# One and a half weight pieces of the last matmul multiplied as fp32 instead of as split halves

**Profiler page.** One profiled execution on the slowest core, in us unless ns is written; L12 is line 12 of the kernel. 1 busy time (PEld: TensorE's weight loads), 2 busy tenths in 40 slices (PEclk: granted clock), 3 DMA queues, 4 the chain that ended last, 5 costly groups with the idle time before them and its releaser, 6 DMA issues.

```text
span 297.0 us, 2983 instructions; the slowest of 8 cores (295.9 to 297.5 us)
## 1 busy us (share of the span) xinstructions
PE 248.2 (84%) x1093; PEld 172.8 (58%) x1093; DVE 221.1 (74%) x207; ACT 204.1 (69%) x209; POOL 12.0 (4%) x31
## 2 busy tenths in 40 slices
PE   0006997699979999899997999979998879898994
PEld 0003443247758888678884787857855545556773
DVE  1334471469878987979678787886967999879995
ACT  2365844216788995968877759776686685869971
POOL 8300000021000000000000000000000000000000
PEclk9999999989999999999999999999999999999999
DMA  7999999999999999999999999999999999999941
GB/s 187 294 333 337 351 331 345 332 346 342 336 341 341 327 349 330 339 337 344 327 346 343 335 348 334 348 341 314 334 348 345 343 312 328 329 352 339 349 163 35
DMA packets 13718, 95.45 MB, mean 321 GB/s; under 512 B 1720, under 2 KB 1864, under 8 KB 2312
## 3 DMA queue, kind: packets, MB, share of 16 engines
q1 hardware_dynamic: 13488, 95.23, 95.2%
q10 hardware_dynamic: 152, 0.02, 0.0%
q0 software_dynamic: 64, 0.01, 0.0%
HBM read 95.00 MB, written 0.26 MB: 321 GB/s over the span
## 4 chain that ended last, share of the span: by engine, by line
DMA 38%; PE 31%; DVE 18%; ACT 10%; issue 2%; SPq 0%; DVEq 0%; ACTq 0%
DMA raw<-ctx_pieces 13%; DMA raw<-ow_pieces 13%; DVE w L629 13%; DMA raw<-qkv_pieces 12%; PE ps L927 11%; PE ps L932 6%; ACT w L353 5%; PE ps L959 5%; ACT ctx_space L335 2%; PE ps L854 2%; PE ps L840 2%; PE ps L846 1%; DVE aw L636 1%; PE ps L895 1%; ACT xn L485 1%
## 5 line engine op out<-in xcount | busy, mean ns | idle before, releaser
L629 DVE TENSOR_TENSOR w<-raw,w 128x2048 fp32r<-128x2048 f32 (+1 forms) x72 | 159.5, 2229 | 29.1 <-ACT w L353 28.7
L353 ACT ACTIVATE w<-raw 128x2048 fp32r<-128x2048 f32 (+1 forms) x72 | 133.7, 1867 | 28.5 <-DMA raw<-qkv_pieces 17.0
L927 PE MATMUL ps<-w,xT 128*128 128x512 f32 x256 | 66.3, 400 | 0.0
L959 PE MATMUL ps<-w,xT 128*128 128x512 f32 x192 | 51.9, 406 | 8.3 <-DVE w L629 6.6
L927 PEld LDWEIGHTS ps<-w,xT 128*128 128x128 f32 x256 | 48.6, 195 | 9.6 <-issue 0.9
L959 PEld LDWEIGHTS ps<-w,xT 128*128 128x128 f32 x192 | 33.8, 188 | 21.6 <-DVE w L629 12.6
L959 PE MATMUL ps<-w,att 128*128 128x512 f32 x120 | 33.0, 410 | 6.7 <-DVE w L629 6.3
L932 PE MATMUL ps<-w,xT 128*128 128x512 f32 x128 | 35.9, 402 | 0.4
L335 ACT ACTIVATE ctx_space<-raw,quant,inv_s 128x2048 uint8<-128x2048 f32 x8 | 16.8, 2098 | 25.7 <-DMA raw<-ctx_pieces 22.6
L959 PEld LDWEIGHTS ps<-w,att 128*128 128x128 f32 x120 | 21.0, 188 | 19.5 <-DVE w L629 12.5
L932 PEld LDWEIGHTS ps<-w,xT 128*128 128x128 f32 x128 | 24.1, 195 | 8.0 <-DVE w L629 3.7
(11 more groups left out here) (141 smaller groups left out, 194.7 us busy)
## 6 DMA issues: line engine op xcount, KB each, us to landing
raw<-qkv_pieces SPq DMA_DIRECT2D x48, 1024.0 KB, 17.0
raw<-ctx_pieces SPq DMA_DIRECT2D x16, 1024.0 KB, 17.3
raw<-ow_pieces SPq DMA_DIRECT2D x16, 1024.0 KB, 12.1
raw<-base_pieces SPq DMA_DIRECT2D x8, 1024.0 KB, 12.4
ctx_space<-aw_pieces SPq DMA_DIRECT2D x2, 544.0 KB, 8.0
x<-x_in SPq DMA_DIRECT2D x1, 1024.0 KB, 7.2
ctx_space<-expert_b_in SPq DMA_DIRECT2D x1, 512.0 KB, 9.3
out<-x SPq DMA_DIRECT2D x1, 128.0 KB, 2.3
```

Of the source, the lines that this page charges most:

```text
L353: act.activation(w[:, i % SLOTS, 0, part], raw[:, slot, part], ACT.Copy).then_inc(w_hi_ready, 1)
L629: dve.tensor_tensor(w[:, i % SLOTS, 1, part], raw[:, slot, part], w[:, i % SLOTS, 0, part].bitcast(fp32), ALU.subtract).then_inc(w_ready, 1)
L927: pe.matmul(rows, lhs(j * KP + k, part), w[:, slot, 0, columns(k)], start=j == 0 and k == 0 and part == 0, stop=False)
L959: ins = pe.matmul(ps[:, BANK[s, c], :], lhs(j * KP + k), w[:, i % SLOTS, part, columns(k)], start=opens and k == 0, stop=closes and k == K ...
```

**Starting point.**

- time, median of 3 runs: 298.96 us (298.9 to 299.34)
- profiled execution, span of core 0, the slowest: 297.5 us (cores 295.9 to 297.5)
- PE (TensorE matmul) busy: 248.2 us, 84%
- DVE (VectorE) busy: 221.1 us, 74%
- ACT (ScalarE) busy: 204.1 us, 69%
- granted TensorE clock, core 0: 1.000

**Computes.**

```python
x = x + xattn(layernorm(x), ctx_4096)          # fake-quantised x1 @ x2
x = x + attn(layernorm(x))                     # qkv, softmax, @ attn_ow + attn_ob
xf = layernorm(x)
probs = softmax(xf @ W_router.T)
topk_probs, topk_idx = top_k(probs, 2)         # normalised, combine = their one-hots
h = einsum('nd,erd->ner', xf, A) * combine
x = x + xf @ W_base.T + b_base + einsum('ner,eor->no', h, B) * 2.0
```

**Patch.** Piece `b,0,3` (`UNSPLIT`) and the second half of piece `b,1,3` (`LAST`) are no longer split. ScalarE copies the last four 64-token activation blocks in fp32 to `x32`, and TensorE multiplies them with the raw slot in fp32: four matmuls of 128x64 by 128x512 for the first, two for the second. They accumulate into the rows 0 to 63. For these pieces the high pass ahead is gone; the first half of `b,1,3` gets its two passes at the very end, and the fp32 matmuls of its second half run ahead of the low pass of `b,1,2`.

```diff
--- before.py
+++ after.py
@@ -65,6 +65,10 @@
 HALVED = AT["o", CH - 1, 2], AT["o", CH - 1, 3], AT["b", OUT_CH - 1, 2], AT["b", OUT_CH - 1, 3]
 HURRY = {i: n for n, i in enumerate(HALVED)}
 HALVES = (slice(0, PIECE // 2), slice(PIECE // 2, PIECE))
+
+
+UNSPLIT = AT["b", 0, PIECES - 1]
+LAST = AT["b", OUT_CH - 1, PIECES - 1]
 MOMENTS_LATE = (2, 2, 4)
@@ -161,6 +165,8 @@
         route_max, top2_sum, top2_inv = (routing[:, 7 * EXPERTS + n:7 * EXPERTS + n + 1] for n in range(3))
         h_parts = work[:, 6, 0:2 * AW]
+        x32 = work[:, 5, 0:KP * NQ].rearrange("p (k t) -> p k t", k=KP)
+
         ps = ctx.enter_context(nc.psum_tensor("ps", [P, 8, COLS], fp32))
         KT_BANK, QT_BANK, SCORES, PROBST, ATT = 3, 4, 5, 6, 7
@@ -189,6 +195,7 @@
         ctx_summed, sums_added, x1_ready = sem("ctx_summed"), sem("sums_added"), sem("x1_ready")
         normalised, own_normalised, own_normalised_late = sem("normalised"), sem("own_normalised"), sem("own_normalised_late")
         xn_turned, xT_hi_ready, xT_ready = sem("xn_turned"), sem("xT_hi_ready"), sem("xT_ready")
+        x32_ready = sem("x32_ready")
         extra_hi_ready, extra_ready, lora_done = sem("extra_hi_ready"), sem("extra_ready"), sem("lora_done")
         w_hi_ready, w_ready, w_used = sem("w_hi_ready"), sem("w_ready"), sem("w_used")
         k_stored, k_turned, kT_ready = sem("k_stored"), sem("k_turned"), sem("kT_ready")
@@ -229,6 +236,10 @@
         def weight_ring(i):
             return ring(CTX_PIECES + i)
+        def splits(i):
+
+            return i + 1 - (i > UNSPLIT)
+
         def extra_parts(n):
             if n == AW_PIECES:
@@ -341,6 +352,12 @@
                 act.wait_ge(w_used, i - SLOTS + 1)
                 act.wait_ge(raw_in[slot], count)
                 act.activation(w[:, i % SLOTS, 0, HALVES[0]], raw[:, slot, HALVES[0]], ACT.Copy).then_inc(half_hi_ready, 1)
+
+            def keep_fp32():
+
+                act.wait_ge(xT_ready, 4 + CH)
+                act.activation(x32, ps[:, OWN_TURN[CH - 1], 0:4 * NQ].rearrange("p (k t) -> p k t", k=4), ACT.Copy)\
+                   .then_inc(x32_ready, 1)
             def split(i):
@@ -521,7 +538,8 @@
                 if i == SPLIT_HW_AT:
                     act.wait_ge(hw_turned, 1)
                     act.activation(hwT[:, 0, :], ps[:, HW_BANK, 0:NQ], ACT.Copy).then_inc(hwT_ready, 1)
-                split(i)
+                if i not in (UNSPLIT, LAST):
+                    split(i)
                 for step, g in after.get(i, ()):
                     step(g)
                 if i == first_b - 1:
@@ -536,6 +554,7 @@
                         own_high(n)
                 if i == first_b:
                     split_extra(AW_PIECES)
+                    keep_fp32()
                 if i == first_b + 1:
                     store_h_parts()
                 if i == first_b + 3:
@@ -625,7 +644,7 @@
                 slot, _ = weight_ring(i)
                 part = HALVES[1] if i in HURRY else slice(0, PIECE)
-                dve.wait_ge(w_hi_ready, i + 1)
+                dve.wait_ge(w_hi_ready, splits(i))
                 dve.tensor_tensor(w[:, i % SLOTS, 1, part], raw[:, slot, part], w[:, i % SLOTS, 0, part].bitcast(fp32),
                                   ALU.subtract).then_inc(w_ready, 1)
@@ -868,10 +888,12 @@
             def halves(i):
-                whole = (w_hi_ready, i + 1), (w_ready, i + 1)
+                whole = (w_hi_ready, splits(i)), (w_ready, splits(i))
                 if i not in HURRY:
                     return ((range(KP), *whole),)
                 first = (half_hi_ready, HURRY[i] + 1), (half_ready, HURRY[i] + 1)
+                if i == LAST:
+                    return ((range(KP // 2), *first),)
                 return (range(KP // 2), *first), (range(KP // 2, KP), *whole)
             def fold_h():
@@ -953,11 +975,23 @@
                 s, c, j = ORDER[i]
+                final = halves(i)[-1][0][-1]
                 for steps, *arrived in halves(i):
                     pe.wait_ge(*arrived[part])
                     for k in steps:
                         ins = pe.matmul(ps[:, BANK[s, c], :], lhs(j * KP + k), w[:, i % SLOTS, part, columns(k)],
-                                        start=opens and k == 0, stop=closes and k == KP - 1)
+                                        start=opens and k == 0, stop=closes and k == final)
+                return ins
+
+            def from_raw(i, steps):
+
+                s, c, j = ORDER[i]
+                slot, count = weight_ring(i)
+                pe.wait_ge(x32_ready, 1)
+                pe.wait_ge(raw_in[slot], count)
+                for k in steps:
+                    ins = pe.matmul(ps[0:NQ, BANK[s, c], :], x32[:, k, :], raw[:, slot, columns(k)],
+                                    start=False, stop=False)
                 return ins
             def own_tokens(i, lhs, last):
@@ -1103,14 +1137,22 @@
                         last_chunk(i)
                 else:
-                    if i < len(ORDER) - 1:
+                    if i + 1 not in (UNSPLIT, LAST, len(ORDER)):
                         own_pass(i + 1, own_x3, 0)
                     if i == TURN_HW_AT:
                         pe.wait_ge(hw_ready, 1)
                         pe.transpose(ps[:, HW_BANK, 0:NQ], h, ident[0:NQ, 0:NQ]).then_inc(hw_turned, 1)
                     if i == ADD_LORA_AT:
                         add_lora()
-                    own_pass(i, own_x3, 1, closes=i == len(ORDER) - 1).then_inc(w_used, 1)
+                    if i == UNSPLIT:
+                        from_raw(i, range(KP)).then_inc(w_used, 1)
+                    elif i == LAST:
+                        own_pass(i, own_x3, 0)
+                        own_pass(i, own_x3, 1, closes=True).then_inc(w_used, 1)
+                    else:
+                        if i + 1 == LAST:
+                            from_raw(LAST, range(KP // 2, KP))
+                        own_pass(i, own_x3, 1).then_inc(w_used, 1)
                     if i == FOLD_H_AT:
                         fold_h()
                     if i < ADD_LORA_AT - 1:
```

**Predicted.** The prediction took TensorE to bound the tail: +2.4 us for the first piece and +0.7 at the end, less some 0.2 of start and 0.3 of waits, gave +2.6 us and 301.6 us, range 300.3 to 302.7.

**Effect.** Slower: a run takes 0.98% more time than it did.

The time rose from 299.15 to 302.13 us (medians of six runs each), a ratio of 1.0098 with a 95% interval of 1.0078 to 1.0119: the kernel became slower by 3.0 us, against a forecast of 301.6 (300.3 to 302.7).

What follows compares the result with a forecast made beforehand.

Steps and rivals of the forecast that it cites:

- The direction, and which engine is the limit: In the tail, TensorE alone carries the waits from 286 us; it gets 2.1 us more work, and VectorE's shorter queue gains nothing.
- The rival: VectorE's queue, unbroken to 292.9 us, sets the end; 3.5 us off it brings about 297.8 us; chance of faster 0.07.
- Where the first piece's cost lands: Around piece (b,0,3): most of the removed high pass's 1.0 us becomes a wait for (b,1,0); the low pass adds +2.4 us.
- the wait absorbs the copy: On ScalarE: copying the activations to fp32, about 0.3 us, is absorbed by TensorE's wait for (b,1,0).
- the fp32 block: Behind the pass of (b,1,0): fp32 matmuls at about 0.85 us each take 3.4 us for the first piece.
- The removed low pass: For piece (b,0,3): the fp32r low pass that fp32 replaces was taken at 1.0 us.
- The last piece: At the end of the tail: four high and low matmuls, 1.0 us, become 1.7 us in fp32, +0.7.
- The waits given back near 286 us: On TensorE near 286 us: 0.3 us of waits for VectorE is given back.
- The sum: Over the tail: +2.4 and +0.7 us, less some 0.2 of start and 0.3 of waits for VectorE, give +2.6 us.

**Why the prediction was right, and what its terms missed.**

**The main cause.** The change made the kernel slower by 3.0 us (302.13 against 299.15) because TensorE, which is nearly full and ends last in the final stage, got six fp32 matmuls for twelve fp32r ones: four for piece (b,0,3), called the first piece below, and two for the second half of (b,1,3), the last. Before, it was busy for 11.16 of the last 11.24 us ahead of the read of the last output. The six take 3.58 + 1.86 = 5.44 us, the twelve about 2.8 (0.23 each). The same kernel with only their format changed to fp32r, and so with other operands (the high parts in place of the fp32 data), has blocks of 0.91 and 0.47 us instead, and the stretch from the normalisation of the core's rows to the read of the last output falls from 29.70 to 25.51 us; before the change it was 26.37. The Trainium skill, "FP8 and Floating Point Precision", section "TensorE Precision Notes", says that true FP32 takes four passes through the array. If an fp32r matmul is counted as one pass, the trace agrees: 3.58 against 0.91 us for four matmuls is 3.9 times.

**The direction, and which engine is the limit: right.** The prediction said that the relief of VectorE and ScalarE would gain nothing. With the splits left out and TensorE's program of before kept, on old data in place of these pieces' products, the kernel took 304.53 us against 304.87 on the same chip (ratio 0.9998, 0.9966 to 1.0030); in its profile late transfers covered part of the relief, and from the core they disturbed least I estimate 0.6 us at best. With the splits kept and the fp32 products in, the stretch is 29.93 us, 0.23 longer than with the full change. The rival, that VectorE's unbroken queue sets the end and 3.5 us off it would bring 297.8 us, read a full queue as a limit; TensorE beside it was as full (11.16 us busy of 11.24, VectorE 10.87) and came last.

**Where the first piece's cost lands: right, its size too small.** The prediction let the first piece's high pass, some 0.9 us, turn for the most part into a wait for the high part of the next piece, (b,1,0), and so it did: the start of that pass moved by only 0.23 us (forecast 0.2). Of the 0.91 us, 0.45 became a wait, and 0.23 went because TensorE was that much behind already: the fp32 copy on ScalarE (0.37 us) had held up an earlier split. That is how the wait absorbs the copy, as forecast. Behind it, to the warming matmuls after the first piece, the prediction had +2.4 us (a low pass of 1.0 becomes 3.4), and +2.88 came. The term that was mis-sized is the fp32 block: 0.85 us for one matmul, from 0.42 between record starts, makes 3.4 us for four; they took 3.58 (0.90 each), and two took 1.86 (0.93 each). The four fp32r matmuls ahead took 1.12 us from start to start, 0.21 over the 0.91 of four in an unbroken row. With the six matmuls in fp32r they took 1.03, so the change of format costs 0.09 there; the rest probably goes with their start out of a wait. The removed low pass was taken at 1.0 us and is 0.91. These three, 0.18, 0.21 and 0.09, are the 0.48 us that were missing.

**The last piece: right in sum, by luck.** The prediction let four fp32r matmuls of 1.0 us become two fp32 ones of 1.7. From the high pass of the last but one piece to the read of the output, 6.14 us became 6.85, +0.71 against +0.7. Two effects were in it that the prediction did not name. With the first piece alone in fp32, the same stretch took 5.72 us: 0.42 us of stalls of TensorE among the splits had gone, which the matmul rows of before don't show and the weight loads do (on core 0 idle 0.40 us for ScalarE at 290.00 and 0.32 for VectorE at 292.93). The fp32 pair then cost 6.85 - 5.72 = 1.13 us more. Two misses of 0.4 us, one each way, made the +0.7 come out.

**The waits given back near 286 us: wrong.** The prediction took 0.3 us off for waits for VectorE there. The stretch they lie in, from the warming matmuls after the first piece to the high pass of the last but one piece, (b,1,2), went from 3.28 to 3.29 us. The gap between the transpose of h and the low pass did shrink, from 0.32 us to 0.20, but the warming pair behind the fp32 block took 0.57 us from start to start where it took 0.46.

**The sum.** The prediction had +2.6 us, the terms measured on a core give +3.37 (-0.23 + 2.88 + 0.01 + 0.71), the median over the cores +3.33, and the time rose by 2.98. The difference between +3.33 and +2.98 lies ahead of this stretch or in the spread of the cores; the interval of the ratio, +2.3 to +3.6 us, holds both, and what it is stays open. So the mechanism was right, but it is in part luck that the forecast of 301.6 us came so near: its terms were 0.7 us under what this stretch shows.

**The two parts alone.** With only the first piece in fp32 the stretch grew by 2.18 us, with only the last half piece by 0.91 (on core 0, 0.26 us of the growth lies ahead of the pass of (b,1,0): with the first piece's high pass kept, TensorE has no wait there that would absorb the fp32 copy). Most of the damage is the first piece, and neither part gains anything by itself. The times of these two (ratios 1.0033 and 1.0019) are not clear of 1 by their intervals; the stretch, steady to 0.05 us on eight cores for the first and on six for the second, is what tells them.

**What to carry to other kernels.**

When two engines are both full to the end, price a trade between them on the one that the chain of waits follows last: here 3.5 us taken off VectorE bought 0.6 at most by my estimate, while 2.7 us more on TensorE (5.44 for 12 x 0.23) cost 3.3. Here an fp32 matmul with 64 stationary columns (0.90 us) replaced two fp32r ones with 128 (0.46 us) over the same 512 columns, at about twice their time. By these numbers unsplitting can pay only where TensorE has that time idle; no run here tries such a place. For effects below the scatter of whole runs, measure a stretch that begins behind the part that varies.

**What the runs showed of the hardware that I had not expected.**

- An fp32 block has edges. The four fp32r matmuls ahead took 1.12 us from start to start, and 1.03 when an fp32r block stood in its place; the two warming matmuls behind took 0.57 us, against 0.46 behind fp32r.
- On core 0 of the kernel before, stalls that cost TensorE 0.42 us stood in no matmul row, only in those of the weight loads (three other cores show 0.18 to 0.22 us of them on matmuls); 24 matmuls took 6.14 us there and 5.72 in the kernel with the first piece alone in fp32.
- A stationary of 64 columns didn't make an fp32r matmul faster than one of 128: with only the format changed, four took 0.91 us with 64 and 0.92 with 128 in the same chain.
